# Two residual sums and a sum of squares on the tensor engine, through identity weights

**Trace summary.** One profiled execution on the slowest core, in us unless ns is written; L12 is line 12 of the kernel. 1 busy time (PEld: TensorE's weight loads), 2 busy tenths in 40 slices (PEclk: granted clock), 3 DMA queues, 4 the chain that ended last, 5 costly groups with the idle time before them and its releaser, 6 DMA issues. The chain is left out here.

```text
span 795.5 us, 15460 instructions
## 1 busy us (share of the span) xinstructions
PE 585.7 (74%) x5442; PEld 342.1 (43%) x5442; DVE 594.5 (75%) x2051; ACT 409.6 (51%) x857; POOL 267.0 (34%) x328
## 2 busy tenths in 40 slices
PE   2999214477878876994546699989999976999164
PEld 1536113265555554663114366564333321556112
DVE  6699699998998999654775578756488884453887
ACT  3543465454544543223443467647588863776254
POOL 6200049787566752300000200010499981002000
PEclk9999756589998999897558789998899995999555
DMA  3000950000000000001000000000000000000001
GB/s 79 0 1 30 312 121 20 14 15 8 8 15 14 1 15 14 14 1 51 4 0 0 2 3 5 4 2 1 2 0 1 1 0 1 2 2 3 0 0 53
DMA packets 36687, 16.28 MB, mean 20 GB/s; under 512 B 21570, under 2 KB 34434, under 8 KB 36226
## 3 DMA queue, kind: packets, MB, share of 16 engines
q1 hardware_dynamic: 36610, 15.29, 7.6%
HBM read 10.05 MB, written 5.24 MB: 19 GB/s over the span
## 5 line engine op out<-in xcount | busy, mean ns | idle before, releaser
L555 PE MATMUL ps<-bandmask,identb 128*128 128x256 bf16 (+1 forms) x864 | 144.8, 304 | 4.4 <-ACT retained L914 4.4
L555 PEld LDWEIGHTS ps<-bandmask,identb 128*128 128x128 bf16 x864 | 87.7, 114 | 50.2 <-issue 28.4
L892 ACT ACTIVATE r_decayed<-r_hist,gb 128x64 f32<-128x64 f32 x256 | 74.9, 340 | 59.6 <-DVE r_hist L1061 58.2
L791 PE MATMUL ps<-ctrl_W,WT 128*128 128x16 f32 x254 | 48.1, 265 | 34.4 <-DVE ctrl_W L1070 33.0
L791 PEld LDWEIGHTS ps<-ctrl_W,WT 128*128 128x128 f32 x254 | 43.2, 202 | 64.2 <-DVE ctrl_W L1070 59.8
L923 ACT ACTIVATE ctrl_W<-ps 128x16 f32<-128x16 f32 x128 | 23.4, 183 | 74.7 <-PE ps L791 60.6
L2059 DVE TENSOR_REDUCE tops<-ps 128x8 f32<-128x1024 f32 x32 | 39.2, 1225 | 18.1 <-PE ps L1945 18.1
L732 POOL TENSOR_TENSOR r_hist<-r_hist,heads_q 128x512 f32<-128x512 f32 x28 | 44.9, 1628 | 21.3 <-DVE r_hist L1061 21.3
L2038 POOL TENSOR_TENSOR t_halves<-t_e 128x512 f32<-128x512 f32 x32 | 40.7, 1271 | 28.7 <-ACT t_e L2009 28.1
L1061 DVE TENSOR_TENSOR r_hist<-r_decayed,ps 128x64 f32<-128x64 f32 x256 | 46.0, 215 | 5.2 <-ACT r_decayed L892 3.5
L1070 DVE TENSOR_TENSOR ctrl_W<-ctrl_W,tail 128x16 f32<-128x16 f32 x127 | 32.4, 255 | 22.3 <-ACT ctrl_W L923 22.0
(11 more groups left out here) (428 smaller groups left out, 1375.6 us busy)
## 6 DMA issues: line engine op xcount, KB each, us to landing
qkv_dram<-f_qkv SPq DMA_DIRECT2D x3, 1024.0 KB, 6.4
heads_k<-qkv_dram SPq DMA_DIRECT2D x1, 1024.0 KB, 7.8
heads_v<-qkv_dram SPq DMA_DIRECT2D x1, 1024.0 KB, 9.8
heads_q<-qkv_dram SPq DMA_DIRECT2D x1, 1024.0 KB, 5.1
o_dram<-r_o SPq DMA_DIRECT2D x8, 128.0 KB, 1.7
r_oT<-o_dram SPq DMA_DIRECT2D x8, 128.0 KB, 3.0
out_dram<-x_res SPq DMA_DIRECT2D x4, 256.0 KB, 2.4
xnT<-in_L_ffn_w_dram SPq DMA_DIRECT2D x2, 256.0 KB, 3.5
```

Source lines behind the costliest of these rows:

```text
L555: nc.tensor.matmul(out, K.identb[:, :], K.bandmask[:, 0:out.shape[-1] // S, :].rearrange("p a k -> p (a k)"), start=start, stop=True, skip ...
L791: nc.tensor.matmul(step_cols(n), K.wt["L0_xattn_A"], gs[:, n % 2, :], start=False, stop=True, skip_group_check=True).then_inc(s["fed"], 1)
L892: nc.scalar.activation(decayed[:, h, :, :], hist[:, t, h, :, 0:HD], ACT.Copy, scale=gam[:, h, t:t + 1]).then_inc(s["decayed"], 1)
```

**Timings so far.**

| what | us |
|---|---|
| median of three runs | 800.51 |
| the profiled execution | 797.23 |
| its span | 795.5 |
| first recurrence's steps (sums at L1061), first to last start | 100.3 to 309.8 |
| second recurrence's gate products (L1070), first to last start | 170.0 to 365.2 |
| 200 to 230 us: VectorE busy | 28.24 of 30 |
| 200 to 230 us: TensorE busy, weight loads busy | 23.04, 16.64 |
| 200 to 230 us: ScalarE busy, GpSimd busy | 14.74, 19.18 |
| 320 to 350 us: VectorE busy, TensorE busy | 18.97, 27.81 of 30 |

**Reference program.**

```python
def step(state, inp):                       # 128 steps, 16 heads of 8
    state = state * jnp.exp(g_t)[..., None, None]
    v_err = (v_t - jnp.einsum('bhkv,bhk->bhv', state, k_t)) * b_t[..., None]
    state = state + jnp.einsum('bhk,bhv->bhkv', k_t, v_err)
    o_t = jnp.einsum('bhkv,bhk->bhv', state, q_t) * scale
...
normed_reads = _rmsnorm(reads, mnorm_scale).reshape(b, s, d)
projected = jnp.concatenate([normed_reads, normed_p20], axis=-1) @ out_W + out_b
return jax.nn.sigmoid(gate_in) * projected
...
x = x + _L0_attn_ref(_layernorm(x, axis=-1), ...)
x = x + _L0_xattn_ref(_layernorm(x, axis=-1), ctx_1024, ctx_1024, ...)
```

**Patch.** The sum of a chunk's squares (`tensor_reduce` on VectorE) and the addition of `q_eps` (GpSimd) become nine matmuls with the identity as weights, accumulated in bank 6 and copied out by ScalarE one step later. The first residual sum drops out of VectorE: `x1` now holds only the gated projection, and both places that need x + x1 get it on TensorE, the centring by a second matmul with `center`, the output projection by two matmuls with the identity. The output is then evacuated with its bias by ScalarE, at t = 16(c+1)+46, in place of VectorE at 16(c+1)+47. The hunks follow in the order GpSimd, TensorE, ScalarE, VectorE; the dropped semaphore and the dropped tile `part` are left out, and the indentation is cut.

```diff
                 pool.wait_ge(s["rstd_mm"], c - 1)
             g.tensor_tensor(out=rstd[:, :], in0=var[:, :], in1=half[:, 0, 0:2], op=ALU.pow).then_inc(s["rstd"], 1)
         if c < NCH:
-            pool.wait_ge(s["read_sums"], c + 1)
-            g.tensor_tensor(out=ms[:, :, :], in0=ms[:, :, :], in1=q_eps[:, :, c * CH:(c + 1) * CH],
-                            op=ALU.add).then_inc(s["mean_sq"], 1)
             pool.wait_ge(s["mean_sq"], c + 1)
             if c:
                 pool.wait_ge(s["o_ready"], c)
...
     pe.wait_ge(s["out_W"], 1)
     pe.wait_ge(s["consts"], 2)
     pe.wait_ge(s["minus_A"], 1)
-    for t in range(FILL_FROM, LAST_T):
+    for t in range(CH + SQUARED, LAST_T):
         n = t - FIRST + 1
         if 0 < n < S:
             pe.wait_ge(s["gated"], n)
             nc.tensor.matmul(step_cols(n), K.wt["L0_xattn_A"], gs[:, n % 2, :], start=False, stop=True,
                              skip_group_check=True).then_inc(s["fed"], 1)
-        if t < WINDOW - CH // 2:
+        if FILL_FROM <= t < WINDOW - CH // 2:
             if t == FILL_FROM:
                 keep_busy(nc, K, half_bank(0, 1), 1)
                 keep_busy(nc, K, half_bank(1, 1), 1)
             keep_busy(nc, K, half_bank((n // CH + 1) % 2, 1), 6 if t < S else 4, start=False)
+        c = chunk_at(t, SQUARED)
+        if c >= 0:
+
+            pe.wait_ge(s["q_eps"], 1)
+            sums = K.bank[6][:, CH * B:CH * B + 2 * CH].rearrange("p (h t) -> p h t", h=2)
+            nc.tensor.matmul(sums, K.ident[:, :], q_eps[:, :, c * CH:(c + 1) * CH], start=True, stop=False,
+                             skip_group_check=True)
+            pe.wait_ge(s["read_sq"], c + 1)
+            for i in range(HD):
+                last = nc.tensor.matmul(sums, K.ident[:, :], osq[:, :, i, :], start=False, stop=(i == HD - 1),
+                                        skip_group_check=True)
+            last.then_inc(s["read_sums"], 1)
         c = chunk_at(t, 17)
         if c >= 0:
             if c:
-                pe.wait_ge(s["x1_part"], c)
+                pe.wait_ge(s["x1"], c)
             nc.tensor.matmul(half_bank(2), K.out_W[:, 1, :],
                              K.npT[:, :].rearrange("p (b t) -> p t b", t=S)[:, c * CH:(c + 1) * CH, :],
                              start=True, stop=False, skip_group_check=True)
...
         c = chunk_at(t, 19)
         if c >= 0:
-            pe.wait_ge(s["x1"], c + 1)
             if c:
                 pe.wait_ge(s["weighted"], c)
-            nc.tensor.matmul(half_bank(3), center[:, :], flat3(times(x1, c)), start=True, stop=True,
+            nc.tensor.matmul(half_bank(3), center[:, :], flat3(times(xT, c)), start=True, stop=False,
+                             skip_group_check=True)
+            pe.wait_ge(s["x1"], c + 1)
+            nc.tensor.matmul(half_bank(3), center[:, :], flat3(times(x1, c)), start=False, stop=True,
                              skip_group_check=True).then_inc(s["centered"], 1)
         c = chunk_at(t, 21)
         if c >= 0:
...
                              skip_group_check=True).then_inc(s["base_mm"], 1)
         c = chunk_at(t, LEAD + CH)
         if c >= 0:
-            pe.wait_ge(s["state"], CH * (c + 1))
             if c:
                 pe.wait_ge(s["x2"], c)
-            nc.tensor.matmul(half_bank(6), K.wt["L0_xattn_Wo"], flat3(state[:, c % 2, :, :]), start=True, stop=True,
+            for i, t_in in enumerate((xT, x1)):
+                nc.tensor.matmul(half_bank(6), K.ident[:, :], flat3(times(t_in, c)), start=(i == 0), stop=False,
+                                 skip_group_check=True)
+            pe.wait_ge(s["state"], CH * (c + 1))
+            nc.tensor.matmul(half_bank(6), K.wt["L0_xattn_Wo"], flat3(state[:, c % 2, :, :]), start=False, stop=True,
                              skip_group_check=True).then_inc(s["out_mm"], 1)
         if TURN_AT <= t < COPY_AT:
             pe.wait_ge(s["w_quant"], STAGES * len(tiles))
...
         c = chunk_at(t, SQUARED)
         if c >= 0:
             act.wait_ge(s["reads"], 4 * (c + 1) if c < NCH - 1 else 4 * c + 2)
+            nc.scalar.activation(osq[:, :, :, :], vv[:, :, :, c * CH:(c + 1) * CH], ACT.Square).then_inc(s["read_sq"], 1)
+        c = chunk_at(t, SQUARED + 1)
+        if c >= 0:
+            act.wait_ge(s["read_sums"], c + 1)
             if c:
-                act.wait_ge(s["read_sums"], c)
-            nc.scalar.activation(osq[:, :, :, :], vv[:, :, :, c * CH:(c + 1) * CH], ACT.Square).then_inc(s["read_sq"], 1)
+                act.wait_ge(s["o_inverse"], c)
+            nc.scalar.activation(ms[:, :, :].rearrange("p h t -> p (h t)"), K.bank[6][:, CH * B:CH * B + 2 * CH],
+                                 ACT.Copy).then_inc(s["mean_sq"], 1)
         c = chunk_at(t, 21)
         if c >= 0:
             act.wait_ge(s["centered"], c + 1)
...
                 act.wait_ge(s["fed"], CH * (c - 1) - 1)
             nc.scalar.activation(flat3(gate[:, c % 2, :, :]), half_bank(5, 1), ACT.Sigmoid,
                                  bias=C["L0_xattn_bg"]).then_inc(s["gate"], 1)
+        c = chunk_at(t, LEAD + CH + 1)
+        if c >= 0:
+            act.wait_ge(s["out_mm"], c + 1)
+            nc.scalar.activation(flat3(times(x1, c)), half_bank(6), ACT.Identity, bias=C["bo0"]).then_inc(s["x2"], 1)
         if COPY_AT <= t < COPY_AT + len(copies):
             act.wait_ge(s["w_turned"], len(turns))
             dst, src = copies[t - COPY_AT]
...
             weigh(NCH - 1)
         if t == S + 1:
             read(NCH - 1)
-        c = chunk_at(t, SQUARED + 1)
-        if c >= 0:
-            dve.wait_ge(s["read_sq"], c + 1)
-            if c:
-                dve.wait_ge(s["o_inverse"], c)
-            V.tensor_reduce(ms[:, :, :], osq[:, :, :, :].rearrange("p h c t -> p h t c"), AX.X,
-                            ALU.add).then_inc(s["read_sums"], 1)
         c = chunk_at(t, SQUARED + 6)
         if c >= 0:
             dve.wait_ge(s["o_inverse"], c + 1)
...
         if c >= 0:
             dve.wait_ge(s["proj"], c + 1)
-            dve.wait_ge(s["xT"], NC)
-            V.scalar_tensor_tensor(flat3(part[:, :, :]), half_bank(2), C["out_b"], flat3(times(K.gT, c)),
-                                   ALU.add, ALU.mult).then_inc(s["x1_part"], 1)
-            dve.wait_ge(s["x1_part"], c + 1)
             dve.wait_ge(s["ctx_turned"], NC)
-            V.tensor_tensor(out=times(x1, c), in0=part[:, :, :], in1=times(xT, c), op=ALU.add).then_inc(s["x1"], 1)
+            V.scalar_tensor_tensor(flat3(times(x1, c)), half_bank(2), C["out_b"], flat3(times(K.gT, c)),
+                                   ALU.add, ALU.mult).then_inc(s["x1"], 1)
         c = chunk_at(t, 23)
         if c >= 0:
...
                 dve.wait_ge(s["base_mm"], c)
             V.scalar_tensor_tensor(rest[:, :, :], gate[:, c % 2, :, :], 1.0, inp[:, :, :], ALU.subtract,
                                    ALU.mult).then_inc(s["rest"], 1)
-        c = chunk_at(t, LEAD + CH + 2)
-        if c >= 0:
-            dve.wait_ge(s["out_mm"], c + 1)
-            V.scalar_tensor_tensor(flat3(times(x1, c)), half_bank(6), C["bo0"], flat3(times(x1, c)),
-                                   ALU.add, ALU.add).then_inc(s["x2"], 1)
         if S <= t < TURN_AT:
             dve.wait_ge(s["raw_loaded"], 16 * 9)
             quantize(2 * (t - S))
```

More of the change, by code:

```diff
@@ L563, in recurrences @@
              "reads", "read_sq", "read_sums", "mean_sq", "o_inverse", "o_ready", "stored", "loaded", "x_turned", "xT", "ctx_loaded",
-             "ctx_turned", "ctx_sq", "rates", "retained", "half", "consts", "minus_A", "proj", "x1_part", "x1", "centered", "ln_sq", "var_mm",
+             "ctx_turned", "ctx_sq", "rates", "retained", "half", "consts", "minus_A", "proj", "x1", "centered", "ln_sq", "var_mm",
              "var", "rstd", "rstd_mm", "weighted", "fed_in", "inp_mm", "inp", "gate_mm", "gate", "rest", "base_mm", "gated", "fed",
@@ L612, in recurrences @@
         osq = gbt[:, :, :].rearrange("p h (c t) -> p h c t", t=CH)
-        part = of_chunk(K.xnT[:, 14 * D:16 * D])
         ln_sq, weighted, fed_in = (sb("r_" + n, [P, CH, B]) for n in ("ln_sq", "weighted", "fed_in"))
```

**After the run.** New time over old: 1.0198, so slower.

The changed kernel took 812.65 us, the median of four runs (812.05 to 816.24), against 799.43 us of the kernel before beside it: a ratio of 1.0198, 95% interval 1.0154 to 1.0242. The change made the kernel slower by about 13 us.

The account below looks back on a forecast made before the run. VectorE sets the first recurrence's pace, but TensorE's full steps make its results late: 11 + 6 - 3 + 1 + 4 = 19 us, taken as 15 for overlap, giving 815 us, range 801 to 824.

Parts of the forecast that it names:

- VectorE is nearly full, but TensorE has no room in a step: First recurrence: VectorE, 28.24 of 30 us busy, sets the pace; TensorE's recurrence matmul (0.4 us) and fillers (0.81) fill the step.
- The nine sum matmuls delay the pair of matmuls that spreads rstd: Step t = 16(c+1)+6: VectorE's product with rstd waits; 1.7 us lost a chunk, some 11 us over six or seven.
- the price of nine matmuls: Nine float32 sum matmuls ahead of the rstd pair: about 2.3 to 2.5 us, from four records taking 0.51 us.
- The two identity matmuls of the residual: Ahead of the output projection, about 0.9 to 1.2 us; with ScalarE's wait before the decay, 1.2 us net a chunk.
- The first chunk costs 1 us, once: Chunk 0: a single cost of 1 us, given without working.
- Behind the first recurrence the change costs 4 us: After t = 127, at the pace of TensorE's round trip: one block of sums, two or three of identities, about 4 us.
- The sum, 19 us, taken down to 15: Whole kernel: 11 + 6 - 3 (saved additions) + 1 + 4 = 19 us slower, taken as 15 for overlapping waits.

**Why the prediction was right, and where its terms were off.**

The main cause. The kernel got slower by 1.98% (799.43 to 812.65 us) because the nine float32 matmuls that now sum the squares, and the two that add the residual, stand in TensorE's list, which is worked off in order, ahead of results that the other engines need at once. The sums are the larger part. The number that shows it: with one square matmul a chunk in place of eight, and everything else as in the change, the ratio to the kernel before falls from 1.0198 to 1.0044, VectorE's wait in that step from 1.75 to 0.24 us, and the chunk (16 steps, at full clock) from 28.92 to 27.36 us (27.28 before the change). The smaller part is the residual's, at a ratio of 1.0077 when moved alone: two more matmuls, and ScalarE, which must wait for the output projection before it can do the next decay.

- *VectorE is nearly full, but TensorE has no room in a step.* Held. VectorE did lose the 1.5 us a chunk, and its busy time in a clean chunk fell from 25.55 to 23.95 us; the chunk grew from 27.28 to 28.92. The receiving TensorE's share of busy time (23.0 of 30 us before) was no measure of the room in the one step that got the work. The Trainium skill ("Perfetto Trace Analysis", section "Optimizing Scalar/DVE Operations") says of work that VectorE and ScalarE can both do that, with VectorE saturated, "offloading some work to Scalar (or even GPSIMD) may make sense". The piece of this change that went from VectorE to ScalarE, the evacuation, did not pay at its new place: it took 0.48 us from VectorE and VectorE waited 0.97 to 1.27 us for the decay behind it.
- *The nine sum matmuls delay the pair of matmuls that spreads rstd, which costs VectorE 1.7 us a chunk net, 11 us in all.* The mechanism held, the size was too large. VectorE waited 1.64 to 1.75 us for the pair; from the gate product of that step to the product with rstd it took 1.22 us before (213.12 to 214.34) and 2.44 after (220.71 to 223.15), so 1.22 us net, 7 us over six chunks. The term that was too large is the price of nine matmuls, "about 2.3 to 2.5 us": they took 2.0 (220.33 to 222.34). Four single-column records in 0.51 us are 0.128 each; sixteen of 32 columns took 1.95, 0.122 each, and their sixteen weight loads 1.87, 0.117 each. By these rows a float32 matmul of 1 or of 32 columns takes about the time of its two weight loads. The Trainium skill ("TensorE: Matmul & The Clock Gate", section "LDWEIGHTS (loading the stationary operand)") gives the load's time by its columns alone; for 128 columns that makes an estimate of 107 ns, and the trace has 117.
- *The two identity matmuls of the residual, and ScalarE waiting for the output projection before the next decay, cost 1.2 us net a chunk, 6 us over five.* At full clock the wait was 0.97 to 1.27 us, less the 0.48 us evacuation: 0.5 to 0.8 net. One chunk met half the clock (about 200 to 207 us) and waited 3.36. Summed, 8.1 us of waits less 2.4 of work are 5.7 us. That this is the forecast's size is luck: half of it (2.9 us) is the one chunk at half clock, which the forecast did not have, and the other four made 2.9 us where it had 4.8. With ScalarE's evacuation put one step later the chunk took 28.07 instead of 28.92 us, and 0.55 us of the 1.27 came back as a wait of the second recurrence's gate product for its tanh, so the larger part of this wait was ScalarE's place and the rest TensorE's list.
- *The first chunk costs 1 us, once.* Missed. It cost 3.96 us of waiting, 3.4 net of the reduction. The granted clock was 0.50 there, the sixteen records took 3.60 us and not 1.95, and the block ran from 132.93 to 136.97. At the 2.0 us of full clock it would have ended 2 us earlier and cost about 1.3 net (an estimate from these rows). The forecast had no working for this term and left out the clock, which in the kernel before, too, was 0.63 on average there (110 to 140 us) and 0.51 at 132 to 135 us.
- *Behind the first recurrence the change costs 4 us.* About right, 3.5: 58.9 against 55.4 us from the end of the first recurrence to the last gate product.
- *The sum, 19 us, taken down to 15 since some waits would overlap.* Measured 13.2 in the medians. With the sizes of the trace the terms make 7.3 + 5.7 - 3 + 3.4 + 3.5 = 16.9 us, and the stretch from the first sum to the last gate product grew by 15.0. So of the 4 us taken off for overlap, 2.1 were the terms' own net error: the sums were 3.7 us too high and the first chunk 2.4 too low, with small ones beside. The other 1.9 us fit an overlap, which no run here shows. That 815 came out so near to 812.65 is in part luck, as these errors offset one another; the path itself (the results that come late, and who waits for them) is what the runs showed.

What did not decide it. The order within the step: with the sums behind the rstd pair the ratio was 1.0192, as 1.16 us of the wait came back at the decay. The number of hand-overs between engines: they were all there when one square matmul was left, at 1.0044. The residual part alone gave 1.0077, the sums alone 1.0158.

The clock plays in, as far as shown as scatter. In the kernel before two chunks of one trace took 27.28 and 29.19 us, at a granted clock of 1.00 and 0.91. In the changed kernel it was 28.92 us at 1.00 and 31.95 at 0.84. No trace here shows that the change itself lowers the clock: three of its chunks running had 1.00. Nor is it ruled out for parts of it: with the sums alone three late chunks were at 0.84 to 0.89, with the residual part alone four at 0.85 to 0.89, and only one trace of each was taken.

**What to carry to other kernels.**

Before work goes from a full engine to one with idle time, look up which step it lands in and what stands behind it in that engine's list. An engine that runs in order and closes a round trip in every step has little room. In an undisturbed step of 1.17 us TensorE's weight loads stood idle for 0.39 us and its matmuls for 0.1, though TensorE was idle for a fifth of the time. Price float32 matmuls of few columns (1 and 32 here) by their weight loads, two each: a sum over eight with the identity was 2.0 us of TensorE for 0.58 us of VectorE. And a wait that is moved can return at the next link: 1.16 of 1.51 us with another order within the step, 0.55 of 1.27 us with the evacuation a step later. Less work in the list took the wait away, 1.75 to 0.24 us.

**What the runs showed of the hardware that was not expected.**

- The granted clock fell in step with the program's own period. With the residual part alone, three chunks running took 30.81, 30.81 and 30.82 us, each with the clock at 0.89. In one of them TensorE waited 1.39 and then 0.71 us for VectorE's gate product, between 221.5 and 224.7 us; from about 225 the clock was at half (1.2 GHz), and back at full from about 232. The same two gaps (1.38 and 0.71 us) stand ahead of a fall at 251 us in the kernel before, but also, 1.38 and 0.71 us long, at 221 to 223 us of that same trace, where the clock stayed. So the gaps do not settle when a fall comes.
- Without filler matmuls in two of sixteen steps the granted clock of three chunks was 0.94, 0.94 and 0.89, where the changed kernel had 1.00 in three chunks running. In two of the three it fell right behind the nine sum matmuls (at 216 and 243 us), which stood there without fillers. That the missing fillers lowered it is not shown: it is one trace, and with all fillers the sums alone had chunks at 0.84 and 0.89. The list that was 0.81 us shorter shortened VectorE's wait by 0.58 us at best (1.75 to 1.17).
